# The gate's product with c in three passes of rounded parts, with a new timetable and a rewritten first graph

## The diff under test

- The gate's product with c, plain float32 before, becomes three float32r matmuls over a high and a low part of c and of the weights. ScalarE writes c_hi, a rounded copy of c; GpSimd (first half) and VectorE (second half) write c_lo, the difference. Both live in the first four slots of the staging buffer. The weight has its split as a fifth split of weights.
- y_out now lies in th's memory, so the tanh of a graph waits for the store of the graph before.
- Nearly all ticks are new. VectorE takes 10 of the 32 copies of turned probabilities instead of 9. The banks are handed on in another order.
- In the first graph, the second half of the first layer's output is worked on tile by tile, with an own bank for the last tile; the small constants are loaded from SyncE's queue first, the identity after the first adjacency matrix; all packing DMAs are issued by SyncE; the filler matmuls are fewer (14, 18, 24 before; 5, 16, 14 after).

```diff
-AT_PACK = (-22, -16, -10, -4, 31, 38, 50, 44)
+AT_PACK = (-18, -12, -6, 0, 6, 12, 69, 76)
-AT_COPY_Z = (-112, -111, -102, -95)
+AT_COPY_Z = (-115, -109, -104, -90)
-AT_EXP_H = (-94, -78)
+AT_EXP_H = (-93, -77)
-AT_NODE = (-280, -235, -226, -222)
+AT_NODE = (-294, -234, -229, -229)
-AT_Z_RECIP = (-98,)
+AT_Z_RECIP = (-99,)
-AT_WEIGHTS = (-106, -105, -104, -103)
+AT_WEIGHTS = (-106, -105, -104, -103, -102)
-BY_VECTOR = (1, 2, 4, 6, 9, 16, 19, 20, 26)
+BY_VECTOR = (0, 1, 5, 6, 7, 10, 15, 19, 21, 22)
+C_LO_BY_POOL = (0,)
+AT_C_HI = (162, 176)
+AT_C_LO = (175, 186)
+LAST_C_HI = (114, 175)
+LAST_C_LO = (116, 176)
...
+        c_hi = stage[:, 0:2]
+        c_lo = stage[:, 2:4]
...
             def gate_c(g, n):
                 oh, kt = divmod(n, 2)
-                pe.wait_ge(c_done, 2 * g + kt + 1)
-                last = mm(gate_bank(g, oh)[:], w_gc[:, kt, oh * P:oh * P + P], c_t[:, kt],
-                          start=False, stop=(kt == KT - 1))
+                pe.wait_ge(c_lo_done[kt], g + 1)
+                if g == 0 and n == 0:
+                    pe.wait_ge(w_lo_done, 5)
+                cols = slice(oh * P, oh * P + P)
+                pairs = [(w[:, 4, kt, cols], a[:, kt]) for w, a in ((w_hi, c_hi), (w_lo, c_hi), (w_hi, c_lo))]
+                last = split_mm(gate_bank(g, oh)[:], pairs, start=False, stop=(kt == KT - 1))
...
+            def split_c_hi(g, half):              # ScalarE
+                act.wait_ge(c_done, 2 * g + half + 1)
+
+                act.wait_ge(s_mm, U * min(g + 1, B - 1) + Q - 1)
+                nc.scalar.copy(c_hi[:, half], c_t[:, half]).then_inc(c_hi_done, 1)
...
+            def split_c_lo(g, half):              # VectorE; GpSimd has the same for half 0
+                dve.wait_ge(c_hi_done, 2 * g + half + 1)
+                vec.tensor_tensor(c_lo[:, half], c_t[:, half], c_hi[:, half].bitcast(F32), ALU.subtract).then_inc(c_lo_done[half], 1)
...
             def tanh(g, oh):
                 act.wait_ge(gate_mm, 2 * g + oh + 1)
-                wait(act, u_done, g)
+                wait(act, stored, 16 * g)
...
             def scale_h(g, t):
-                act.wait_ge(agg_done, 2 * g + t // 2 + 1)
+                if g == 0 and t == 2:
+                    act.wait_ge(tile_agg, 1)
+                else:
+                    act.wait_ge(agg_done, 2 * g + t // 2 + 1)
...
+            def first_back():                     # VectorE, in place of the pairwise stages of graph 0
+                dve.wait_ge(tile_e, 1)
+                vec.scalar_tensor_tensor(hx[:, 2], hx[:, 2], 0.0, x_in[:, 0, 2], ALU.max, ALU.add).then_inc(tile_res, 1)
...
                 if g == 0 and n == 2 * NT - 1:
-                    keep_going(24)
+                    keep_going(14)
```

More of the change, by code:

```diff
@@ L30 @@
 AT_COPY = tuple(4 * u + 12 for u in range(32))
-AT_LOAD_X = (-324,)
-AT_LOAD_ADJ = (-221,)
-AT_PACK = (-22, -16, -10, -4, 31, 38, 50, 44)
[L34 to L50, removed]
-AT_NODE = (-280, -235, -226, -222)
[L52 to L55, removed]
-AT_Z_RECIP = (-98,)
[L57 to L61, removed]
@@ L62 @@
-AT_COPY_RECIP = (100, 153)
-AT_COPY_Z = (-112, -111, -102, -95)
-AT_EXP_Z = (-113, -113, -106, -103)
-AT_SCALE_H = (-96, -96, -82, -81)
-AT_EXP_H = (-94, -78)
[L67 to L75, removed]
-AT_MASK_BACK = (-132,)
-AT_X1_FRONT = (-65,)
-AT_X1_BACK = (-58,)
-AT_WEIGHTS = (-106, -105, -104, -103)
@@ L80 @@
-IDENT_IN, WEIGHTS_IN = -323, -220
-FIRST, LAST = -324, 286
-BY_VECTOR = (1, 2, 4, 6, 9, 16, 19, 20, 26)
+AT_LOAD_X = (-320,)
+AT_LOAD_ADJ = (-182,)
+AT_PACK = (-18, -12, -6, 0, 6, 12, 69, 76)
+AT_STORE = (278,)
+AT_ATTEND_V = (57, 57, 58, 59, 105, 105, 106, 106, 126, 126, 137, 138, 138, 138, 138, 139)
+AT_TURN_F2 = (-149,)
+AT_TURN_RECIP = (99, 150)
+AT_PROJECT_V = (0, 6, 12, 19)
+AT_TURN_Z = (-109, -108, -102, -92)
+AT_AGGREGATE = (-108, -107, -103, -99, -94, -85, -78, -77)
+AT_GATE_X = (164, 172, 191, 203)
@@ new lines @@
+AT_GATE_C = (192, 196, 206, 208)
+AT_TURN_X1 = (-55, -49)
+AT_PROJECT_QK = (-42, -37, -33, -25, -16, -13, -12, -5)
+AT_TURN_Y = (253, 262)
+AT_NORMALISE = (112, 174)
+AT_C_HI = (162, 176)
+AT_C_LO = (175, 186)
+AT_MASK_Z = (-145, -137, -130, -125)
+AT_LEAKY = (-141, -115, -110, -107)
+AT_COPY_V = (16, 21)
+AT_GATED = (228,)
+AT_NODE = (-294, -234, -229, -229)
+AT_RECIP = (75, 136)
+AT_RESIDUAL = (-86, -70)
+AT_ELU = (-83, -69)
+AT_BIAS = (-118,)
+AT_Z_RECIP = (-99,)
+AT_STATS_1 = (-80, -65)
+AT_SPLIT_X1 = (-51, -48)
@@ new lines @@
+AT_STAGE_LO = (-24, -22, -10, -4)
+AT_STATS_2 = (262, 262)
+AT_APPLY = (265, 267)
+AT_COPY_RECIP = (98, 158)
+AT_COPY_Z = (-115, -109, -104, -90)
+AT_EXP_Z = (-118, -116, -112, -107)
+AT_SCALE_H = (-100, -98, -79, -79)
+AT_EXP_H = (-93, -77)
+AT_TANH = (198, 215)
+AT_COPY_X1 = (-58, -52)
+AT_STAGE_HI = (-27, -26, -16, -8)
+AT_NORM_2 = (269,)
+AT_GATE_SUM = (235,)
+AT_ADD_F1 = (-142, -134, -126, -123)
+AT_GATE_PARTS = (185,)
+AT_NORM_1 = (-65, -56)
+AT_MASK_FRONT = (-160,)
+AT_MASK_BACK = (-132,)
@@ L84 @@
+AT_X1_FRONT = (-62,)
+AT_X1_BACK = (-60,)
+AT_WEIGHTS = (-106, -105, -104, -103, -102)
+WEIGHTS_IN = -181
+FIRST, LAST = -320, 278
+BY_VECTOR = (0, 1, 5, 6, 7, 10, 15, 19, 21, 22)
+C_LO_BY_POOL = (0,)
 BANK_F2 = 1
-BANK_Z = (0, 2, 1, 1)
-BANK_AGG = (0, 2)
+BANK_Z = (1, 0, 2, 0)
+BANK_AGG = (1, 2)
 BANK_V = (0, 2)
-BANK_ROWS = (0, 2)
+BANK_ROWS = (1, 0)
 BANK_GATE = (1, 2)
-BANK_X1 = (0, 1)
+BANK_X1 = (0, 0)
 BANK_QK = (0, 2, 2, 0)
@@ L97 @@
 FIRST_BIAS = (-154,)
-FIRST_PROJECT_QK = (-45, -43, -44, -42, -19, -14, -10, -6)
+FIRST_PROJECT_QK = (-48, -46, -47, -45, -16, -13, -12, -5)
+SECOND_LOAD_ADJ = (-230,)
 SECOND_MASK_FRONT = (-228,)
-SECOND_TURN_F2 = (-168,)
+SECOND_TURN_F2 = (-172,)
 LAST_BUT_ONE_TURN_Y = (242, 243)
@@ L103 @@
 LAST_BUT_ONE_APPLY = (283, 284)
-LAST_ATTEND_V = (54, 55, 55, 55, 104, 104, 104, 104, 118, 122, 129, 129, 140, 140, 140, 140)
-LAST_TURN_RECIP = (102, 139)
+LAST_GATE_BANK = next(k for k in range(3) if k not in BANK_Y)
+LAST_ATTEND_V = (57, 57, 58, 59, 105, 105, 106, 106, 118, 122, 129, 129, 140, 140, 140, 140)
+LAST_TURN_RECIP = (99, 139)
 LAST_GATE_X = (112, 120, 133, 141)
@@ L184, in two_layer_gat @@
         th = sb("th", [P, KT, N])
+        y_out = th[:].rearrange("p k (t i) -> p (k t) i", t=2)
         diff = sb("diff", [P, KT, N])
         summ = sb("summ", [P, KT, N])
[L187 to L190, removed]
+        w_hi = sb("w_hi", [P, 5, KT, H], F32R)
+        w_lo = sb("w_lo", [P, 5, KT, H], F32R)
         wf = sb("wf", [P, 2, H])
@@ L284, in two_layer_gat @@
         c_done = sem("c_done")
+        c_hi_done = sem("c_hi_done")
+        c_lo_done = [sem(f"c_lo_done{k}") for k in range(2)]
         gate_x_mm = sem("gate_x_mm")
@@ L296, in two_layer_gat @@
         applied_back = sem("applied_back")
+        tile_agg = sem("tile_agg")
+        tile_e = sem("tile_e")
+        tile_res = sem("tile_res")
+        tile_y = sem("tile_y")
         block = ctx.enter_context(nc.Block())
@@ L305, in pack_ends, with agg_bank @@
                     stage[j * DK:j * DK + DK, first:second + 1:second - first].bitcast(F32))
+        def agg_bank(g, t):
+            return misc[BANK_Z[3]] if g == 0 and t == 3 else misc[BANK_AGG[t // 2]]
         def rows_bank(g, half):
@@ L312, in gate_bank @@
                 return misc[BANK_GATE[oh]]
-            return (misc[BANK_ROWS[0]], ps_s[1])[oh]
-        def by_scalar(g, h, part):
-            return g == 0 and h < 2 and part >= 2
+            return (misc[LAST_GATE_BANK], ps_s[1])[oh]
         @block.sync
         def _(sp):
+            sp.dma_start(fc_in, w_fc).then_inc(consts_in, 16)
+            sp.dma_start(attn_in[:], w_attn).then_inc(consts_in, 16)
             def load_x(g):
@@ L335, in load_weights @@
                                  w.rearrange("(t p) o -> p t o", p=P)).then_inc(weights_in, 16)
-                sp.dma_start(raw[:, 3 * KT:4 * KT],
-                             wg_t[H:2 * H].rearrange("(t p) o -> p t o", p=P)).then_inc(weights_in, 16)
-                sp.dma_start(w_gc[:], wg_t[0:H].rearrange("(t p) o -> p t o", p=P)).then_inc(weights_in, 16)
+                for n, half in ((3, wg_t[H:2 * H]), (4, wg_t[0:H])):
+                    sp.dma_start(raw[:, KT * n:KT * n + KT],
+                                 half.rearrange("(t p) o -> p t o", p=P)).then_inc(weights_in, 16)
             def pack_head(g, h):
@@ L345, in pack_head @@
                 for part in range(PARTS):
-                    if not by_scalar(g, h, part):
-                        sp.dma_start(*pack_ends(h, part)).then_inc(packed[h], 16)
+                    sp.dma_start(*pack_ends(h, part)).then_inc(packed[h], 16)
             def store(g):
@@ L352, in store @@
                     sp.wait_ge(applied, NT * (g + 1))
-                    sp.dma_start(dst, y_out[:]).then_inc(stored, 16)
+                    sp.dma_start(dst, y_out).then_inc(stored, 16)
                 else:
@@ L362, in _ @@
                     load_x(g)
-                for g, n in due(AT_LOAD_ADJ, tick, B):
```

(119 more changed lines are left out.)

## The computation

```python
def L0(x, adj, W_fc, W_attn):                       # first layer, one head
    h = x @ W_fc.T; f1 = h @ a1; f2 = h @ a2
    s = where(adj == 0, -1e9, leaky_relu(f1[:, None] + f2[None, :], 0.2))
    return elu(softmax(s) @ x)

def L1(x, adj, Wq, Wk, Wv, Wg, bg):                 # second layer, 8 heads of 32
    q, k, v = x @ Wq.T, x @ Wk.T, x @ Wv.T
    c = softmax(where(adj != 0, q @ k.T / sqrt(32), -inf)) @ v      # per head
    gate = sigmoid(concatenate([c, x], axis=2) @ Wg.T + bg)
    return gate * x + (1.0 - gate) * c

x = layernorm(x + L0(x, ...))
x = layernorm(x + L1(x, ...))
```

## Where the time went without the edit

| what | value |
|---|---|
| median of 3 runs | 974.87 us |
| profiled execution: its own time, its span | 973.16 us, 971.4 us |
| TensorE matmul busy | 940.7 us (97%) |
| VectorE busy | 865.2 us (89%) |
| ScalarE busy | 786.5 us (81%) |
| GpSimd busy | 281.9 us (29%) |
| plain float32 matmul of the gate with c | 128 records, two for each of the 64 matmuls |
| granted clock of TensorE, mean | 0.996 |

### Profiler output for the unedited kernel

The page is one execution under the profiler, slowest core; times in us unless marked ns, Lnnn a source line. Parts: engine busy times, 40 slices in busy tenths (PEclk is TensorE's granted clock), DMA queues, the critical chain, the costliest instruction groups (busy, mean ns, idle before and its releaser), DMA issues. The chain is left out here.

```text
span 971.4 us, 21661 instructions
## 1 busy us (share of the span) xinstructions
PE 940.7 (97%) x7044; PEld 728.7 (75%) x7044; DVE 865.2 (89%) x2369; ACT 786.5 (81%) x1904; POOL 281.9 (29%) x308
## 2 busy tenths in 40 slices
PE   7799999999999999999999999999999999999996
PEld 6686877778787787877778787777878778787664
DVE  6699899899999989999998999989999998988864
ACT  2288888978888798888879888897888879888783
POOL 2212042232313323241242315223231432322112
PEclk9999999999999999999999999999999999999999
DMA  5272703636244363524536342463624436341511
GB/s 188 58 182 71 170 23 89 173 88 154 63 113 108 88 174 88 130 63 110 134 89 174 70 124 69 100 162 88 159 60 115 103 88 153 88 109 39 135 25 44
DMA packets 64077, 103.48 MB, mean 107 GB/s; under 512 B 9280, under 2 KB 27104, under 8 KB 63968
## 3 DMA queue, kind: packets, MB, share of 16 engines
q1 hardware_dynamic: 63616, 101.55, 41.9%
q10 hardware_dynamic: 352, 0.56, 0.3%
HBM read 26.58 MB, written 8.39 MB: 36 GB/s over the span
## 5 line engine op out<-in xcount | busy, mean ns | idle before, releaser
L923 ACT ACTIVATE probs<-ps_s,s_min 128x512 f32<-128x512 f32 x512 | 359.5, 702 | 117.0 <-DVE s_min L701 104.4
L701 DVE CUSTOM_DVE_ANT_0 ps_s<-ps_s,mask_add 128x512 f32<-128x512 f32 x512 | 354.0, 695 | 63.1 <-PE ps_s L405 60.9
L416 PE MATMUL ps_t<-ident,probs 128*128 128x128 f32 x2048 | 310.5, 274 | 2.3 <-DVE probs_t L691 0.5
L416 PEld LDWEIGHTS ps_t<-ident,probs 128*128 128x128 f32 x2048 | 247.9, 141 | 84.3 <-issue 37.1
L405 PE MATMUL ps_s<-qk_pack 128*128 128x512 f32 x512 | 255.0, 498 | 4.5 <-ACT probs L923 2.3
L914 ACT COPY probs_t<-ps_t 128x512 f32<-128x512 f32 x368 | 219.6, 597 | 0.3 <-PE ps_t L416 0.3
L405 PEld LDWEIGHTS ps_s<-qk_pack 128*128 128x128 f32 x512 | 96.7, 189 | 49.7 <-ACT probs L923 22.6
L519 PE MATMUL misc<-x_in,z_t 128*128 128x256 f32 x512 | 126.1, 380 | 1.3 <-ACT z_t L943 1.3
L431 PE MATMUL ps_c<-probs_t,v 128*32 128x256 f32 x2048 | 124.2, 382 | 0.0
L1072 POOL TENSOR_TENSOR diff<-x_t,c_t 128x1024 f32<-128x1024 f32 x15 | 35.7, 2380 | 250.2 <-DVE c_t L709 250.2
L923 ACT ACTIVATION_READ_ACCUMULATOR probs<-ps_s,s_min 128x1 f32 x512 | 107.1, 209 | 0.0
(11 more groups left out here) (98 smaller groups left out, 1420.3 us busy)
## 6 DMA issues: line engine op xcount, KB each, us to landing
qk_pack<-stage SPq DMA_DIRECT2D x508, 128.0 KB, 2.8
adj_in<-adj SPq DMA_DIRECT2D x16, 1024.0 KB, 7.1
x_in<-x SPq DMA_DIRECT2D x16, 512.0 KB, 4.0
out<-y_out SPq DMA_DIRECT2D x15, 512.0 KB, 3.1
qk_pack<-stage ACTq DMA_DIRECT2D x4, 128.0 KB, 3.4
out<-y_out SPq DMA_DIRECT2D x2, 256.0 KB, 2.3
probs_t<-wq_t SPq DMA_DIRECT2D x1, 256.0 KB, 6.6
probs_t<-wk_t SPq DMA_DIRECT2D x1, 256.0 KB, 6.8
```

The costliest lines, as they stand in the source:

```text
L416: last = turn(ps_t[u % 2][:, kt * P:kt * P + P], probs[:, u % 2, kt * P:kt * P + P], ident[:])
L701: vec.tensor_tensor_reduce(ps_s[u % 2][:], ps_s[u % 2][:], mask_add[:, g % 2, qt], -SCALE, BIG, ALU.add, ALU.min, s_min[:, u:u + 1]).then_ ...
L923: fun(probs[:, u % 2], ps_s[u % 2][:], ACT.Exp, bias=s_min[:, u:u + 1], scale=-1.0, accum_out=s_sum[:, h, qt:qt + 1]).then_inc(s_exp, 1)
```

## Timing with the edit

Run time went up by 2.0%.

The changed kernel takes 992.3 us (median of 6 runs, 990.13 to 997.54), the kernel before 974.36 us (median of 6 as well): ratio 1.0198, 95% interval 1.0182 to 1.0213. It is 18 us slower, where some 9 us less had been forecast.

A forecast was written before the change was run, and what follows sets the result against it. TensorE was taken to bound the kernel, the other engines keeping up: 974.9 - 10.2 + 1.5 - 0.5 + 0.7 = 966.4 us, set at 965.5 for idle time the new order may close; range 961.5 to 971.0 us.

The forecast's parts named there:

- What bounds the kernel: In the middle, TensorE bounds, busy 297.93 of 300 us; lost columns are lost time if VectorE and ScalarE keep up.
- The gate's product, three passes of 0.70 us for one of 0.86: Gate's product with c, four swaps in each of 16 graphs: 64 x 0.16 = 10.2 us less.
- Small waits of TensorE for VectorE: Each graph: extra VectorE work takes 1.3 us of its idle time, making TensorE wait about 0.1 us, 1.5 us in all.
- The rival forecast: VectorE, 96% busy, delivers masks and copies late; TensorE waits about 0.9 us a graph, 978 us; slower given 0.06.
- The start, -0.5 us: Kernel start: fifth weight split costs 1.0 us before the reciprocal, single-tile work after the last aggregation saves about 1.5 us.
- The end, +0.7 us: Kernel end: the split of c's last half stands between c and the last gate product, adding 0.7 us.
- The new timetable: New order may close some of the 2 us TensorE idles in each 300, moving the forecast from 966.4 to 965.5 us.

## Review

### Why the prediction was wrong

The main cause of the slowdown is the order of transfers on SyncE's queue. The change issues the packing of the last two heads of each graph later, at ticks 69 and 76 of a round instead of 50 and 44, and puts the 1 MB adjacency load of a coming graph between them, at tick 74, so that the last head's four 128 KB transfers queue behind it with 12 ticks, some 5.5 us, left to the score that needs them. They land 7.5 us after their issue, and TensorE, which bounds the kernel, stands idle for 1.3 to 3.3 us in each of 13 graphs. With only those two packing ticks put back the changed kernel took 948.8 us instead of 992.3; with the late packing kept and only the adjacency load moved behind it, 949.8; and the same order put alone on the kernel before made it 33.5 us slower (1007.0 against 973.6). The Trainium skill, in "DMA: Bandwidth & Descriptors", section "Queues, rings and completion order", says that on each DMA engine the descriptors of a ring are consumed in ring order. By that rule the packing must wait for the load's share ahead of it, and the traces agree: 7.5 us to landing behind the 1 MB, 4.5 us with the 1 MB behind. The kernel before had its last three packings behind the same load too, and they took 6.3 us, but they were issued 10 us and more ahead of their scores.

Where the 43.5 us lie: the spans of the two traces, with and without the bad order, differ by 988.3 - 944.4 = 43.9 us. 31.2 us are TensorE's 15 waits for the transfers, longest 3.3. Five times between the first and the last graph the granted clock then fell to about 0.51 for 3.4 us, and half of that is lost: 5 x 1.7 = 8.5 us. Of the other 4 us, 1.0 stands before the first score (51.02 against 50.00 us) and 1.4 behind the last graph's first score (69.4 us to the end against 68.1), where the clock fell once more; where the rest, some 2 us, lies is not shown.

Point by point:

- **What bounds the kernel** (TensorE, VectorE able to keep up): right. With the transfers in order TensorE is busy for 300.00 us of 300 in the middle, VectorE for 281.99.
- **The gate's product, three passes of 0.70 us for one of 0.86, 64 times, -10.2 us**: right. Taking the three passes back, with the transfers in order, costs 9.0 us: 0.69 us a round in the middle, where 0.64 was forecast, 11.0 us over 16 graphs, of which the end takes 2 back.
- **Small waits of TensorE for VectorE, +1.5 us**: they didn't come; between 60 and 900 us TensorE, with the transfers in order, waits 1.6 us in all, none of it for VectorE. The rival forecast, 978 us from a late VectorE, had the right side and the wrong mechanism.
- **The start, -0.5 us, as tile-by-tile work was to give back more than the extra split costs**: wrong. The first score starts at 51.02 us instead of 48.27. The rows below, from the timeline of the changed kernel, show the chain: the reciprocal ends at 29.1 us instead of 26.8, since the first masking of z starts 1.1 us later (14.55 against 13.41), and the fifth weight split, 1.1 us, and two more node terms of the second graph, 0.35 us each, run ahead of it; VectorE makes up some 0.6 us of this. And the last copy of z now comes behind the work that the reciprocal releases.

```profile
28.95 0.17 DVE L858 RECIPROCAL z_rec<-z_sum 128x4 f32<-128x4 f32 x1
...
30.62 0.57 ACT L998 COPY z_t<-misc 128x512 f32<-128x512 f32 x1
...
31.24 3.78 PE L541 MATMUL misc<-x_in,z_t 128*128 128x256 f32 x8 [3.61 <-ACT z_t L998]
```

  The last aggregation starts 3.0 us later than before (31.24 against 28.26), more than the tile-by-tile work behind it gives back. It also takes 3.78 us against 1.99: the granted clock from 31.3 to 34.9 us is 0.50, the 1.2 GHz level, where it was 1.00 before; it fell while TensorE stood idle for 3.6 us.
- **The end, +0.7 us for the split of c's last half**: right mechanism, too small. TensorE waits 1.8 us for the low part of the last half of c, where the plain product had no such wait:

```profile
974.31 0.50 PE L416 MATMUL misc<-stage,w_hi 128*128 128x512 f32 x1 [1.82 <-DVE stage L774]
```

- **The new timetable, to close some of the 2 us that TensorE idles in each 300, about -1 us in all**: mis-sized. It was taken as a repair of small gaps and is worth 1.43 us a round, 15.9 us in all with the rest of the change but the gate. By this term alone the forecast would have missed: with the transfers in order the kernel takes 948.8 us, well below the stated 961.5 to 971.0. TensorE's 0.35 us wait a round for the output's normalisation is gone. The rest lies in how matmuls follow each other: summed from start to next start over ten rounds of the TensorE timeline, and with the plain product in both, scores took 11.4 us a round before and 10.5 with the new order, the transposes of the probabilities 13.5 and 13.1, and of the 32 scores 2 instead of 5 came straight behind those transposes. The other groups of matmuls moved by at most 0.4 us either way, the gate's plain product up by 0.4. A score's step depends on its neighbour: 0.32 to 0.37 us behind a transpose, 0.23 to 0.28 behind the last pass of a projection or of the gate with x. Why is not shown, and what of it is due to which tick wasn't tried.
- **The transfers**: missing from the sum, and that is the step that failed. The prediction went through the ticks as orders of work on the compute engines ("as long as the other two engines keep up") and asked nothing of SyncE's queue, although the changed ticks stood in the diff: packing 6 and 7 from 50 and 44 to 69 and 76, the adjacency load in a round from tick 35 to 74, between them, and the x load from 60 to 64, now ahead of both. The term put at nothing measured 43.5 us.

In one sum: 973.6 before, -15.9 for the timetable and its company, -9.0 for the gate, +43.5 for the order of the transfers, which is 992.2 of 992.3. Each term is the difference of two measured kernels, so the sum closes by the way it is built and is no further proof.

### What to carry to other kernels

When a timetable is rewritten, read the DMA queue's row as a stream of its own: for each small transfer that a matmul waits for, list what lies ahead of it in the queue, in bytes, and compare the landing that this gives with the tick of the consumer. Big prefetches belong behind the small urgent transfers of the same stretch: moving one 1 MB load by four ticks was worth 42.5 us here. And a kernel that came out slower may still hold two good parts; undoing it one part at a time showed a version 2.6% faster than the kernel before.

### What the runs showed that was not expected

- A short stall can cost more than itself. After 5 of the 15 waits the granted clock fell from 1.00 to about 0.51, the 1.2 GHz level, for 3.4 us. The waits before a fall were 1.6, 2.0, 3.3, 2.7 and 2.4 us long; waits of 2.6 and 2.5 us passed without one. So the length of the wait alone does not decide it. At the end of the kernel the same 1.8 us wait stands in three traces: the clock fell behind it in the changed kernel and with the adjacency load moved behind, and stayed at 1.00 with the two packing ticks put back. The runs of the changed kernel spread over 7.4 us (six, 990.13 to 997.54), those with the packing ticks put back over 4.0 us (four); whether the falls of the clock make this difference is not shown.
- How long a packing transfer of 128 KB takes depends on what lies ahead of it. Over a whole kernel the median is 2.4 us in the changed one, 2.8 in the one before. Eight behind the 512 KB of x took 4.5 us, twelve behind the 1 MB adjacency load in the kernel before 6.3, and four behind both loads 7.5.
